# Attention and expert kernel: order of row scaling and slot stores, mask matmuls by 32x32 tiles, evictions and early table moved

### Which function is being tuned?

```python
h = concatenate([patches(x) @ W + b + pos, txt], axis=1)      # 16 x 192 x 256
# attention, on layernorm(h): 16 heads of 16
w = floor(24 + 96 * sigmoid(signal))                          # one width for all, from the data
scores = where(abs(i - j) <= w // 2, q @ k.T / 4, -1e30)
h = h + (softmax(scores) @ v @ W_o) @ Wfc + bfc
# experts, on xf = layernorm(h)
idx = argmax(xf @ Wr + br);  gate = softmax(xf @ Wr + br)[idx]
h = h + gate * (gelu(xf @ W1[idx] + b1[idx]) @ W2[idx] + b2[idx])
```

### What does the change do?

GpSimd scales the rows of the first text (`normalise_new`) ahead of the slot stores (`enter`), and two `XF` fills come one or two slots later. One mask tensor replaces two; sixteen DMAs rearrange it into `mask_rows`, and sixteen 32x32 matmuls, one for each 32 rows of the array and 32 output partitions, replace four 128x128 ones; they wait for the step's last exp at once. VectorE evicts three of the four turned banks of a text step (before: two, and ScalarE two). The early table is made in three parts, in steps 1, 2 and 3 of the last pair (before: all in step 1). After the loop the first tokens are turned ahead of a fill and of the last probabilities, and the result of tile 1 comes ahead of the late table.

```diff
--- before.py
+++ after.py
@@ -74,10 +74,10 @@
     (0, "A"): [("TT", T1, -1)], (0, "B"): [("K", T1, 0)], (0, "C"): [("ONT", T1, -1), ("XF", T0, -1), ("RK", 0, -2)],
     (1, "A"): [("Q", T1, 0)], (1, "B"): [("FC", T1, -1)], (1, "C"): [("XT", T0, 1)],
     (2, "A"): [("TT", TI, -1)], (2, "B"): [("V", T1, 0)],
-    (2, "C"): [("ONT", TI, -1), ("XF", T1, -1), ("XT", T1, 1)],
-    (3, "A"): [("Q", TI, 0)], (3, "B"): [("FC", TI, -1)], (3, "C"): [("K", T0, 1), ("XT", TI, 1)],
-    (4, "A"): [("TT", T0, 0)], (4, "B"): [("K", TI, 1)], (4, "C"): [("ONT", T0, 0), ("XF", TI, -1), ("Q", T0, 1)],
-    (5, "A"): [("V", T0, 1)], (5, "B"): [("FC", T0, 0), ("V", TI, 1)], (5, "C"): [("LG", 0, -1), ("IMG", 0, 2)],
+    (2, "C"): [("ONT", TI, -1), ("XT", T1, 1)],
+    (3, "A"): [("Q", TI, 0)], (3, "B"): [("FC", TI, -1)], (3, "C"): [("XF", T1, -1), ("K", T0, 1), ("XT", TI, 1)],
+    (4, "A"): [("TT", T0, 0)], (4, "B"): [("K", TI, 1)], (4, "C"): [("ONT", T0, 0), ("Q", T0, 1)],
+    (5, "A"): [("XF", TI, -1), ("V", T0, 1)], (5, "B"): [("FC", T0, 0), ("V", TI, 1)], (5, "C"): [("LG", 0, -1), ("IMG", 0, 2)],
 }
 
 
@@ -273,8 +273,8 @@
         ones_b = sb("ones_b", [128, 128], BF16)
         eye_b = sb("eye_b", [128, 128], BF16)
         upper_b = sb("upper_b", [128, 128], BF16)
-        mask_t = sb("mask_t", [128, 384], BF16)
-        mask_i = sb("mask_i", [128, 256], BF16)
+        mask = sb("mask", [128, 640], BF16)
+        mask_rows = sb("mask_rows", [128, 4, 640], BF16)
         bv_bc = sb("bv_bc", [128, D])
         bfc_bc = sb("bfc_bc", [128, D])
         br_bc = sb("br_bc", [128, E])
@@ -353,6 +353,7 @@
         apart_wait = {e.engine: sem(f"apart_wait{i}") for i, e in enumerate((nc.tensor, nc.vector, nc.gpsimd, nc.sync))}
         embed_in = [sem(f"embed_in{i}") for i in range(len(PATCH_PARTS))]
         weights_in = sem("weights_in")
+        mask_in = sem("mask_in")
         biasrow_in = sem("biasrow_in")
         zeroed = sem("zeroed")
         diag_in = sem("diag_in")
@@ -515,11 +516,16 @@
                     r = (2 * P + t) * SEQ + IMG
                     sp.dma_start(rows_dram[r:r + TXT, :], hx[:, t, :]).then_inc(rows_out[t], 16)
 
+            sp.wait_ge(set_dve, 4)
+            for g in range(4):
+                for c in range(4):
+                    sp.dma_start(mask_rows[32 * g:32 * g + 32, c, :], mask[32 * c:32 * c + 32, :]).then_inc(mask_in, 16)
             place_text_v(0, 0)
             place_image_v(0)
             load_text(1)
 
 
+            sp.wait_ge(mask_in, 256)
             sp.wait_ge(pads_out, 32)
             sp.wait_ge(patch_done, 4)
             sp.wait_ge(set_pe, 2)
@@ -704,11 +710,15 @@
                 P, j = divmod(k, 6)
                 t, m = divmod(j, 2)
                 z = kz[P % 2]
-                n, mask = (384, mask_t) if t < TI else (256, mask_i)
-                for g in range(4):
-
-                    wait(pe, exped, 4 * (k - 1) + g + 1)
-                    mm(S[g][:, 0:n], eye_b[:, :], mask[:, :], start=True, stop=False)
+                lo, n = (0, 384) if t < TI else (384, 256)
+                wait(pe, exped, 4 * k)
+                if k == 0:
+                    pe.wait_ge(mask_in, 256)
+                for c in range(4):
+                    for g in range(4):
+                        r = slice(32 * g, 32 * g + 32)
+                        mm(S[g][32 * c:32 * c + 32, 0:n], eye_b[r, 32 * g:32 * g + 32], mask_rows[r, c, lo:lo + n],
+                           start=True, stop=False)
                 await_drained(pe, ("Q", P, t))
                 if t < TI:
                     await_drained(pe, ("K", P, t))
@@ -877,11 +887,11 @@
 
             L = NP - 1
             values(STEPS - 2)
-            fill(("TT", L, T1))
-            turn_probs(turns(STEPS - 1, False) + turns(STEPS - 1, True))
             pe.wait_ge(early_ready, 1)
             turn_tokens(0, 0)
+            fill(("TT", L, T1))
             turn_tokens(1, 1)
+            turn_probs(turns(STEPS - 1, False) + turns(STEPS - 1, True))
             pe.wait_ge(experts_in, 16 * E + 16)
             e, after = expert_of(0), expert_of(1)
             up(0, 0, 0, 0)
@@ -1029,8 +1039,6 @@
                 for key in fills(P, j, "B"):
                     drain(key)
                 exps(k, 3)
-                if len(second) == 2:
-                    probs_out(second[0])
                 for key in fills(P, j, "C"):
                     drain(key)
 
@@ -1271,9 +1279,7 @@
             link(v.tensor_scalar(tmp_d, tmp_c, 1.0, None, ALU.add))
             link(v.reciprocal(tmp_c, tmp_d))
             link(v.tensor_scalar(width, tmp_c, MAX_W - MIN_W, MIN_W, ALU.mult, ALU.add))
-            v.tensor_scalar(mask_t[:, :], dist_sb[:, 0:384], width, BIG, ALU.is_gt, ALU.mult)
-            v.tensor_scalar(mask_i[:, :], dist_sb[:, 384:640], width, BIG, ALU.is_gt, ALU.mult)\
-                .then_inc(set_dve, 1)
+            v.tensor_scalar(mask[:, :], dist_sb[:, :], width, BIG, ALU.is_gt, ALU.mult).then_inc(set_dve, 1)
             def drain(key):
 
                 kind = key[0]
@@ -1338,11 +1344,8 @@
                 v.tensor_copy(tile_expert[:, first:first + n], ex)
                 v.tensor_copy(tile_row[:, first:first + n], ro).then_inc(ready, 1)
 
-            def early_table():
-
-                await_drained(dve, ("COUNT", 0, 0))
-                count_tiles()
-                write_tiles(EARLY_TILES, E * 24, 0, 0.0, early_ready)
+            def early_rest():
+
                 link(v.tensor_scalar(early_cum[:, :], t_cum[:, :], float(EARLY_TILES), None, ALU.min))
                 v.tensor_copy(early_num[:, 0:1], early_cum[:, 0:1])
                 link(v.tensor_tensor(early_num[:, 1:E], early_cum[:, 1:E], early_cum[:, 0:E - 1], ALU.subtract))
@@ -1365,7 +1368,7 @@
                     probs_out(key)
                 for key in fills(P, j, "B"):
                     drain(key)
-                for key in second[len(second) // 2:]:
+                for key in second:
                     probs_out(key)
                 for key in fills(P, j, "C"):
                     drain(key)
@@ -1373,12 +1376,18 @@
                     ln1(P + 1, [T0, T1, TI])
                 if j == 0 and P >= 2:
                     place_tokens(P - 2)
-                if j == 1 and P == NP - 1:
-                    early_table()
+                if P == NP - 1:
+                    if j == 1:
+                        await_drained(dve, ("COUNT", 0, 0))
+                        count_tiles()
+                    if j == 2:
+                        write_tiles(EARLY_TILES, E * 24, 0, 0.0, early_ready)
+                    if j == 3:
+                        early_rest()
+            tokens(0, 0)
             norm_out(("TT", NP - 1, T1))
+            tokens(1, 1)
             probs_out(("TR", STEPS - 1, 1))
-            tokens(0, 0)
-            tokens(1, 1)
 
             def result(s, r, q, u):
 
@@ -1405,8 +1414,8 @@
             tokens(3, 1)
             take_ranks(("RK", NP - 1, 0))
             place_tokens(NP - 1)
+            result(1, 1, 1, 1)
             late_table()
-            result(1, 1, 1, 1)
             tile(2, 0, 2, 2)
             tile(3, 1, 3, 3, ahead=False)
             tokens(5, 1)
@@ -1486,12 +1495,12 @@
                 if P < NP - 1:
                     normalise(P + 1, [T0, T1, TI], P + 3)
                     add_bias(P + 1, T0)
-                if P >= 2:
-                    enter(P - 2)
                 if P:
                     normalise_new(P - 1, T1)
                 if P < NP - 1:
                     add_bias(P + 1, T1)
+                if P >= 2:
+                    enter(P - 2)
                 if P:
                     normalise_new(P - 1, TI)
                 if P < NP - 1:
```

### What does the profiler show before the change?

One profiled execution on the slowest core, in us unless ns is written; L12 is line 12 of the kernel. 1 busy time (PEld: TensorE's weight loads), 2 busy tenths in 40 slices (PEclk: granted clock), 3 DMA queues, 4 the chain that ended last, 5 costly groups with the idle time before them and its releaser, 6 DMA issues.

```text
span 612.0 us, 15360 instructions
## 1 busy us (share of the span) xinstructions
PE 561.7 (92%) x5608; PEld 464.9 (76%) x5609; DVE 282.5 (46%) x825; ACT 285.2 (47%) x907; POOL 193.7 (32%) x236
## 2 busy tenths in 40 slices
PE   5898999989989899899898979799999999999992
PEld 2456777767777687687675769689999999999991
DVE  7546776856857679569676732311111111111100
ACT  0137576665756666556655735122233333322220
POOL 1504151452531714435313505241222222222211
PEclk9999999999989999899999989899999999999997
DMA  7530121331223012112130635186556665555300
GB/s 272 165 100 23 41 93 31 100 40 43 79 58 100 24 42 96 40 32 89 41 101 24 233 151 120 21 325 214 175 192 204 210 214 191 189 198 192 115 10 0
DMA packets 28063, 70.19 MB, mean 115 GB/s; under 512 B 10107, under 2 KB 15764, under 8 KB 22886
## 3 DMA queue, kind: packets, MB, share of 16 engines
q1 hardware_dynamic: 23270, 58.10, 29.1%
q0 software_dynamic: 4736, 11.31, 6.1%
HBM read 57.49 MB, written 10.59 MB: 111 GB/s over the span
## 4 chain that ended last, share of the span: by engine, by line
PE 68%; POOL 10%; DVE 7%; DMA 4%; ACT 4%; SPq 3%; issue 3%; DVEq 0%; POOLq 0%
PE bank L844 17%; PE bank L861 17%; PE bank L648 6%; PE bank L711 3%; PE bank L718 3%; POOL xhat L1448 3%; PE bank L742 3%; POOL slot_table L1466 3%; ACT prob L954 3%; PE bank L653 2%; PE bank L668 2%; PE bank L765 2%; PE bank L747 2%; DMA rows_sb<-rows_scratch,tmeta 2%; DMA slot_table<-meta,slot_i 1%
## 5 line engine op out<-in xcount | busy, mean ns | idle before, releaser
L954 ACT ACTIVATE prob<-bank,nmax 128x192 f32<-128x192 f32 (+1 forms) x384 | 130.7, 432 | 79.4 <-DVE nmax L1176 79.4
L1042 ACT ACTIVATE hidT<-bank,w_sb 128x128 f32<-128x128 f32 x248 | 70.8, 369 | 150.7 <-PE bank L844 150.7
L844 PE MATMUL bank<-tokT,w_sb 128*128 128x128 f32 x992 | 117.6, 277 | 2.8 <-issue 2.1
L844 PEld LDWEIGHTS bank<-tokT,w_sb 128*128 128x128 f32 x992 | 116.5, 193 | 4.7 <-issue 3.3
L861 PE MATMUL bank<-w_sb,hidT 128*128 x496 | 114.5, 384 | 0.0
L1176 DVE TENSOR_REDUCE nmax<-bank 128x2 f32<-128x384 f32 (+1 forms) x192 | 85.1, 506 | 55.5 <-PE bank L718 47.0
L861 PEld LDWEIGHTS bank<-w_sb,hidT 128*128 128x128 f32 x496 | 92.8, 192 | 12.1
L1505 POOL DMA_INDIRECT out<-y_sb,tmeta x31 | 31.1, 1002 | 145.1 <-DVE y_sb L1388 143.1
L1388 DVE SCALAR_TENSOR_TENSOR y_sb<-bank,tmeta,rows_sb 128x256 f32<-128x256 f32 x31 | 15.0, 483 | 99.7 <-PE bank L861 99.7
L742 PE MATMUL bank<-cst,prob 128*128 128x128 f32 x384 | 57.1, 281 | 1.6 <-ACT probT L961 0.5
L648 PE MATMUL bank<-xT,wqkv_sb 128*128 128x128 f32 x384 | 53.4, 284 | 3.9 <-DVE probT L1185 1.9
(11 more groups left out here) (195 smaller groups left out, 755.8 us busy)
## 6 DMA issues: line engine op xcount, KB each, us to landing
w_sb<-in_w SPq DMA_DIRECT2D x31, 1028.0 KB, 4.7
w_sb<-in_w SPq DMA_DIRECT2D x8, 1024.0 KB, 5.3
rows_scratch<-hx SPq DMA_DIRECT2D x16, 256.0 KB, 2.5
h<-in_txt SPq DMA_DIRECT2D x16, 128.0 KB, 3.2
rows_scratch<-hx SPq DMA_DIRECT2D x16, 128.0 KB, 2.4
w_sb<-in_patches SPq DMA_DIRECT2D x1, 1536.0 KB, 10.6
w_sb<-in_patches SPq DMA_DIRECT2D x1, 768.0 KB, 7.8
wqkv_sb<-in_w_qkv SPq DMA_DIRECT2D x1, 768.0 KB, 6.7
```

The source lines that it names most:

```text
L844: last = mm(up_ps[r][n][:, 128 * (f % 4):128 * (f % 4) + 128], w1_sb[:, c, k * FF + 128 * f:k * FF + 128 * f + 128], tokT[:, r, k, :], sta ...
L954: last = a_(prob[:, k % 2, g, c], S[g][:, c], ACT.Exp, bias=nmax[:, g, i:i + 1])
L1042: last = a_(hidT[:, r, f, :], up_ps[r][n][:, 128 * (f % 4):128 * (f % 4) + 128], ACT.Gelu, bias=w1_sb[:, c, 2 * FF + f:2 * FF + f + 1])
```

### How fast was the old version?

| | before |
|---|---|
| median of three runs | 613.63 us |
| profiled execution, its own time | 613.85 us |
| its span in the trace | 612.0 us |
| mean granted TensorE clock | 0.982 of full speed |
| TensorE busy | 561.7 us (92%) |
| VectorE busy | 282.5 us (46%) |
| ScalarE busy | 285.2 us (47%) |
| GpSimd busy | 193.7 us (32%) |
| an eviction of `probT`, 128x384, on VectorE / on ScalarE | 0.545 us x64 / 0.540 us x64 |

### What happened to the run time?

New time over old: 0.9519, so faster.

| | before | after |
|---|---|---|
| median of four runs | 614.25 us | 584.96 us (582.11 to 588.11) |
| ratio to before, 95% interval | | 0.9519 (0.9485 to 0.9554) |
| profiled execution, its own time / its span | 613.85 / 612.0 us | 583.45 / 581.6 us |
| mean granted TensorE clock | 0.982 | 0.991 |

A forecast was written before the change was run, and what follows sets the result against it. The prediction took TensorE to bound the pair loop, from 40 to about 350 us. Its terms: 613.6 - 9 - 6 + 2 + 0.5 - 3.5 + 2 = 599.6 us, rounded to 600, range 591 to 608.

The forecast's parts named there:

- the wait: Pair loop: TensorE waits five times for GpSimd's scaled hx rows, 9.5 us in all; scaling first takes back 9 us.
- the forecast's loop terms: Pair loop and its start: 9 us (hx wait) and 6 us (masks) gained, 2 us (evictions) and 0.5 us (mask transfers) lost.
- the discount: Masks in the loop: of 11 us saved only 6 kept, as masks wait for all four exps and TensorE meets ScalarE and VectorE sooner.
- Evictions: Text steps: VectorE takes 32 more evictions of 0.54 us, in series before later ring evictions; 2 us lost.
- Mask transfers at the start: Kernel start: the sixteen mask transfers may cost 0.5 us.
- The end: After the loop: result of tile 1 ahead of the late table gains 3.5 us; first gathers may wait, 2 us lost.
- The loss: End: early table and its slot stores finish later, so the first gathers, met earlier by TensorE, may wait; 2 us lost.
- The forecast's slowest case: Whole kernel: tiles do not overlap, VectorE's evictions stall the ring and late gathers hold the end; about 620 us, slower 0.05.
- stalls in the ring: Slowest case, text steps: VectorE's series of evictions stalls the ring by 0.3 us in each of 32 steps.
- the late gathers: Slowest case, end of the kernel: late gathers hold the end; no size of their own given.

### Why was the forecast too small?

The main cause of the measured 29 us is that TensorE, which bounds the pair loop, no longer waits for the rows of `hx` that GpSimd scales. With the slot stores and the two fills alone put back, the kernel took 602.6 us against 585.0: 17.6 us. The cheaper masks come second, with 11.4 us. The forecast took the wait for 9 us, the sum of five waits (9.5 us). That step failed in its size: it priced the wait at its length on the kernel before. Two things were missing.

- **The clock.** The forecast counted the wait and not what it does to TensorE's clock. After two of the five waits before, the granted clock fell to a mean of 0.57 to 0.58 over 4 us, mostly the lower level of 1.2 GHz, and the pair took 41.6 us instead of 40.0. With the old order put back three of seven stretches had such a fall, and their pairs took 40.6 us instead of 39.1. Without the wait the loop ran at full clock from 80 to 320 us. The Trainium skill ("TensorE: Matmul & The Clock Gate", Part 1) says that the clock is gated by how busy the array has recently been. The trace agrees in part, with 0.58 after one wait and 1.00 in the 4 us after that: three of the five equal waits before had no fall behind them.
- **The wait grows when TensorE gets faster.** It ends 11.6 us after GpSimd has started on the next pair's rows, with or without the other changes, so what TensorE gains in between only lengthens it: it was 1.9 us each before, and with the mask tiles 2.3 us (9.5 and 11.4 us in five).

The traces of before and after alone divide the gain of the loop (23.5 us) more evenly: 9.5 us of waits and 3.2 us of slow clock for `hx`, 13.8 us for the masks, less 3.3 us of other waits that grew. Either way the forecast's loop terms, 12.5 us in all, were about half of what came.

**Masks: the mechanism held, the discount was too large beside the other changes.** The forecast put the sixteen tiles at 0.35 us a step, 11 us in all, and kept 6 because exps and evictions would be met sooner. They took 0.31 us (text) and 0.26 us (image), and with the wide masks alone put back the kernel took 596.4 us, 11.4 us more. That the saving needs tiles on different rows of the array is shown by a kernel in which all sixteen used the first 32 rows: 0.78 us a text step and 601.0 us in all. The Trainium skill ("TensorEngine Tiling (Array Packing)", Key Properties) says that different tiles can load weights and multiply in parallel; these runs agree, 0.31 against 0.78 us. The waits for exps in the loop sum to 2.1 us, before 0.6; no run changed the common wait for the last exp alone. On the kernel before, the discount was about right: the mask tiles alone, put into it, gave 4 us (611.0 against 614.9). Of their 13.8 us, longer waits took 8.6: 4.9 for ScalarE's evictions, 1.9 for `hx`, 1.8 for exps.

**Evictions: the wrong sign.** The forecast charged 2 us for VectorE evicting three of four banks in series. With the third eviction alone put back on ScalarE the kernel took 590.8 us, 5.8 us more (4.0 us by the ratios to before, whose intervals overlap, so the size is uncertain; in the traces a pair at full clock took 37.5 us against 36.7). ScalarE came to it only behind the step's exps, and a fill of TensorE waited 0.6 us for its bank once a pair. The forecast looked at how much VectorE had to do, and not at what stood ahead of the same eviction on ScalarE. The gain depends on the first change: with the wait for `hx` in place a pair at full clock took 39.1 us with the third eviction on either engine.

**Mask transfers at the start: no cost.** Forecast 0.5 us. TensorE waited 0.8 us for them, but ended another wait in the same time: its first mask started at 39.16 us, before at 39.35.

**The end: 1.5 us forecast (3.5 gained, 2 lost), 6.7 us measured** with that part alone put back (591.7 us). The gain was bigger, for the same reason as above: before, TensorE had waited 3.6 us for the result of tile 1, which VectorE made behind the late table, and the next sixteen matmuls took 5.25 us against 3.47 at full clock (granted clock 0.76 from 390 to 397 us). The loss did not come: the early table in three parts did not hold up the first gathers. In order of time before, and then after, the turned tokens of the second tile and the first expert matmuls behind them:

```profile
354.43 0.44 PE L812 MATMUL bank<-cst,rows_sb 128*128 128x128 f32 x2 [1.01 <-DMA rows_sb<-rows_scratch,tmeta]
357.00 3.04 PE L844 MATMUL bank<-tokT,w_sb 128*128 128x128 f32 x16 [2.12 <-issue]
```

```profile
328.77 0.41 PE L822 MATMUL bank<-cst,rows_sb 128*128 128x128 f32 x2 [0.33 <-DVE tokT L1309]
...
331.02 2.02 PE L854 MATMUL bank<-tokT,w_sb 128*128 128x128 f32 x16 [0.97 <-issue]
```

The last probabilities are now turned while VectorE copies the tokens. Before, TensorE stood still there for 2.1 us, and the expert matmuls behind that ran at the slow clock (3.04 us against 2.02, granted clock 0.60). VectorE's copy ended at 355.33 us and so explains only some 0.5 us of the 2.1; for the rest the profile names no cause, and 1.0 us of such a wait is left after the change. What remains at the end are two waits for expert weights, 2.4 us in all; the transfer behind the longer one, in the chain of waits of the changed kernel:

```profile
373.26 8.67 DMA w_sb<-in_w
```

The four parts put back one at a time cost 17.6 + 11.4 + 5.8 + 6.7 = 41.5 us, more than the 29 us of the whole: each was measured beside the other three. With one part missing, the savings of the others are worth less, as the masks show (4 us alone, 11.4 us beside the rest). The forecast added its terms as if they didn't touch each other.

The forecast's slowest case was added up wrongly: with the masks 14.4 us dearer and 9.6 us of stalls in the ring its own terms make about 628 us, and not 620, before anything for the late gathers. None of it came: the tiles did overlap.

Open is which half of the reordering was needed (GpSimd's order or the later fills; by the times in the changed kernel's trace, an estimate, either would have been enough), why the clock fell after some of the equal waits only, and what the common wait for the last exp costs by itself.

### What carries over to other kernels?

A wait that ends with a chain of another engine takes back what the waiting engine gains between the start of that chain and its end (here 0.37 of 1.7 us a pair): find where the chain starts, and value other changes with the wait removed. A saving on the engine that bounds a loop also moves it closer to its other partners: the mask tiles alone lost 8.6 of their 13.8 us to longer waits. A wait of TensorE of some 2 us can cost more than its length, since the matmuls behind it may run at half the clock; look at the granted clock in the windows behind each repeated wait. For an eviction that can go to either engine, ask what stands ahead of it on each, not which of them is busier.

### What did the runs show of the hardware?

- After waits of TensorE of 1.9 to 2.4 us the lower clock level followed in 7 of 15 cases (two of five before, three with the old order put back, two with the mask tiles alone); one such fall made a pair 1.1 to 1.6 us longer.
- Sixteen 32x32 bf16 matmuls of 384 columns on sixteen tiles took 0.31 us, 19 ns each. They started within 0.05 us. On the four tiles of one row group they took 0.78 us and started in four batches, about 0.16 us apart. Four 128x128 matmuls of as many columns took 0.65 us.
- Sixteen transfers of 32 partitions x 1280 bytes kept the issuing queue busy for 10.2 us (27.59 to 37.74 us), and TensorE waited 0.8 us for them (1.1 us in the run with the third eviction on ScalarE).
